# A chunked recurrence on VectorE: far contribution and reciprocal issued between partial sum and linear update, diagonal matrices made by GpSimd

## The diff under test

It does three things in the scan. (1) The matrices w_diag are made by GpSimd, one 4x4 matrix for each of the steps 0 to 5, as soon as w of that step is there; TensorE waits for each matrix by a new semaphore, diag_made, and VectorE's two hand-overs are gone. (2) The reciprocal is issued at step 3 between the partial sum and the linear update, and reads tau of step 2 (RHO_STEP 2). ScalarE's square and rho_diag stay at its step 3. (3) `take_far_back` of step 7 is issued ahead of the linear update of step 7; the wait for its completion stands after it, ahead of the slope product of step 7.

```diff
-    NEAR, BY_PE, HANDED = 8, 6, (4, 6)
+    NEAR, BY_PE = 8, 6
-    RHO_STEP = 3
+    RHO_STEP = 2
@@
         def parts_of(c):
-            return 4 * c - 2
+            return 2 * c - 2
@@ GpSimd
+            pool.wait_ge(mem_set, 1)
+            for c in range(NCH):
+                for u in range(BY_PE):
+                    if c >= 1:
+                        pool.wait_ge(slope_out, 2 * c - 1)
+                    pool.wait_ge(w_made, c * CH + u + 1)
+                    pool.tensor_scalar(w_diag[:, u, :], ident[0:B, 0:B], w[:, 0, u:u + 1], None, ALU.mult).then_inc(diag_made, 1)
             pool.wait_ge(rescaled, NCH)
@@ TensorE, far_rows
-                pe.wait_ge(slope_parts, parts_of(c) + 3)
+                pe.wait_ge(diag_made, c * BY_PE + 1)
+                if c >= 1:
+                    pe.wait_ge(slope_parts, parts_of(c) + 2)
@@
                 for u in range(BY_PE):
-                    if u == HANDED[0]:
-                        pe.wait_ge(slope_parts, parts_of(c) + 4)
+                    pe.wait_ge(diag_made, c * BY_PE + u + 1)
                     m = pe.matmul(far, w_diag[:, u, :], far_cells(c, u), start=False, stop=(u == BY_PE - 1))
@@ VectorE
-                def hand_over(lo, hi):
-                    shape = [B, hi - lo, B]
-                    tt(w_diag[:, lo:hi, :], w[:, 0, lo:hi].unsqueeze(2).to_broadcast(shape),
-                       ident[0:B, 0:B].unsqueeze(1).to_broadcast(shape), ALU.mult).then_inc(slope_parts, 1)
@@
                 def take_far_back():
                     dve.wait_ge(slope_kept, 2 * c + 1)
                     s = far_slopes(c)
                     counted(stt(s, far_cells(c, BY_PE), w[:, 0, BY_PE:BY_PE + 1], s, ALU.mult, ALU.add))
-                    dve.wait_ge(scan_chain, done)
@@
                 for t in range(CH):
+                    if t == RHO_STEP + 1:
+                        dve.reciprocal(rho[:, 2:3], tau[:, RHO_STEP:RHO_STEP + 1]).then_inc(rho_inverted, 1)
+                    if t == BY_PE + 1:
+                        take_far_back()
+                        far_at = done
                     add_linear(t)
                     if t == CH - 1:
                         break
                     if t == BY_PE + 1:
-                        take_far_back()
+                        dve.wait_ge(scan_chain, far_at)
                     turn_slopes(t)
-                    if t == HANDED[0] - 1:
-                        hand_over(0, HANDED[0])
-                    if t == HANDED[1] - 1:
-                        hand_over(*HANDED)
-
-                    if t == RHO_STEP:
-                        dve.reciprocal(rho[:, 2:3], tau[:, RHO_STEP:RHO_STEP + 1]).then_inc(rho_inverted, 1)
```

More of the change, by code:

```diff
@@ L261, in seq_postln_kernel @@
             sem, "kv_prods_done products_done slope_parts slope_out slope_kept scan_chain y_made w_made T_made tau_made".split())
-        partial_made, slope_ready, rescaled, rho_inverted, rho_made, rho_out, rho_kept, mem_scaled, wT_done, wT_kept = map(
-            sem, "partial_made slope_ready rescaled rho_inverted rho_made rho_out rho_kept mem_scaled wT_done wT_kept".split())
+        diag_made, partial_made, slope_ready, rescaled, rho_inverted, rho_made, rho_out, rho_kept, mem_scaled, wT_done, wT_kept = map(
+            sem, "diag_made partial_made slope_ready rescaled rho_inverted rho_made rho_out rho_kept mem_scaled wT_done wT_kept".split())
         w_rows_made, mem_added, mem_set, root_made, ggT_done, ggT_kept, cross_done, cross_kept, xw_made = map(
```

## The program it belongs to

```
def step(M, kv):
    k_t, v_t = kv
    v_pred = einsum('bf,bfd->bd', k_t, M)
    surprise = norm(v_t - v_pred)
    M = M + eta_c * surprise * (k_t outer v_t)
    return (_ln2(M), None)          # (M - mean) * rsqrt(var + 1e-5), over both axes of M
```

## Where the time went without the edit

| | |
|---|---|
| median of 3 runs | 1486.1 us (1486.07 to 1487.14) |
| profiled execution | 1486.25 us, span 1484.4 us |
| VectorE busy | 1023.4 us (69%), 5224 instructions |
| ScalarE busy | 830.6 us (56%), 2661 instructions |
| TensorE matmul busy | 1125.4 us (76%), 8846 instructions |
| GpSimd busy | 357.9 us (24%), 363 instructions |
| the scan | about 614 to 1295 us, some 21 us a chunk |

### Profiler output for the unedited kernel

The page is one execution under the profiler, slowest core; times in us unless marked ns, Lnnn a source line. Parts: engine busy times, 40 slices in busy tenths (PEclk is TensorE's granted clock), DMA queues, the critical chain, the costliest instruction groups (busy, mean ns, idle before and its releaser), DMA issues.

```text
span 1484.4 us, 29667 instructions
## 1 busy us (share of the span) xinstructions
PE 1125.4 (76%) x8846; PEld 734.7 (49%) x8846; DVE 1023.4 (69%) x5224; ACT 830.6 (56%) x2661; POOL 357.9 (24%) x363
## 2 busy tenths in 40 slices
PE   6998998998998997056655666556665566589996
PEld 3665665666666776033333333333333333268995
DVE  3555555556545555699999998999998989854344
ACT  3555555565642443066666666666666666634552
POOL 4765676666742001000000000000000000014214
PEclk9999999999999997555555555555555555589999
DMA  4000000000000111250000000000000000002211
GB/s 179 1 2 1 1 1 2 1 1 1 1 8 1 39 40 48 62 194 9 9 9 9 7 9 8 9 7 9 9 8 9 7 9 8 3 1 68 82 52 50
DMA packets 54991, 36.29 MB, mean 24 GB/s; under 512 B 31392, under 2 KB 50728, under 8 KB 54064
## 3 DMA queue, kind: packets, MB, share of 16 engines
q1 hardware_dynamic: 52336, 30.94, 7.2%
q0 software_dynamic: 1536, 3.15, 0.7%
q10 hardware_dynamic: 960, 0.31, 0.2%
HBM read 18.91 MB, written 13.97 MB: 22 GB/s over the span
## 4 chain that ended last, share of the span: by engine, by line
DVE 42%; PE 12%; issue 4%; ACT 1%; DMA 1%; SPq 1%; DVEq 0%; ACTq 0%; POOLq 0%; POOL 0%
DVE level L1245 13%; DVE partial L1245 8%; DVE slope L1245 6%; DVE y L1245 5%; DVE step_w L1245 5%; PE bank L1033 2%; PE bank L1048 2%; PE bank L993 2%; PE bank L1004 2%; PE bank L879 1%; PE bank L885 1%; DVE prods L1245 1%; DVE xw L1533 1%; DVE x_rows L1245 0%; DVE tab L1242 0%
## 5 line engine op out<-in xcount | busy, mean ns | idle before, releaser
L503 POOL TENSOR_SCALAR probs<-probs,row_stats 128x512 f32<-128x512 f32 (+3 forms) x256 | 273.5, 1083 | 144.7 <-DVE row_stats L1258 144.6
L1756 ACT ACTIVATE probs<-masked,row_stats 128x512 f32<-128x512 f32 (+3 forms) x256 | 141.5, 554 | 166.3 <-DVE row_stats L1151 165.5
L1873 ACT ACTIVATE w<-level,y 4x2 f32<-4x2 f32 x512 | 151.2, 295 | 145.1 <-DVE y L1245 126.8
L1885 ACT ACTIVATE tau<-w,partial,slope 4x1 f32<-4x1 f32 x480 | 185.1, 386 | 51.9 <-DVE partial L1245 9.6
L541 POOL TENSOR_TENSOR rho<-level,neg_half 4x1 f32<-4x1 f32 x1 | 0.5, 537 | 690.6 <-DVE level L1528 690.6
L851 PE MATMUL bank<-kg_all,mem 64*128 64x32 f32 x248 | 59.3, 400 | 108.9 <-ACT mem L1857 108.9
L1245 DVE SCALAR_TENSOR_TENSOR level<-slope,w,partial 4x36 f32<-4x36 f32 (+15 forms) x512 | 116.9, 228 | 26.9 <-DVE partial L1245 3.5
L1245 DVE SCALAR_TENSOR_TENSOR slope<-now,w,slope 4x80 f32<-4x80 f32 (+14 forms) x512 | 131.0, 256 | 1.5 <-issue 0.3
L1245 DVE SCALAR_TENSOR_TENSOR partial<-now,step_w,level 4x36 f32<-4x36 f32 (+15 forms) x512 | 116.7, 228 | 19.3
L1151 DVE CUSTOM_DVE_ANT_0 masked<-bank,mask 128x512 f32<-128x512 f32 (+3 forms) x256 | 115.0, 486 | 7.6 <-PE bank L616 6.5
L616 PE MATMUL bank<-qk_pair 64*128 64x256 f32 (+3 forms) x512 | 106.5, 493 | 13.2 <-DVE row_stats L1151 12.3
(11 more groups left out here) (324 smaller groups left out, 2370.6 us busy)
## 6 DMA issues: line engine op xcount, KB each, us to landing
scratch_gram<-gram SPq DMA_DIRECT2D x3, 768.0 KB, 3.8
weights<-in_W SPq DMA_DIRECT2D x2, 1024.0 KB, 12.8
gg_rows<-scratch_g SPq DMA_DIRECT2D x128, 4.0 KB, 1.6
gg_rows<-scratch_gm SPq DMA_DIRECT2D x128, 4.0 KB, 1.6
vv_rows<-scratch_vt SPq DMA_DIRECT2D x128, 8.0 KB, 1.7
weights<-in_we SPq DMA_DIRECT2D x1, 2048.0 KB, 9.1
spare<-in_we SPq DMA_DIRECT2D x1, 2048.0 KB, 13.8
scratch_y<-vT_all SPq DMA_DIRECT2D x8, 256.0 KB, 2.3
```

The source lines that it names most:

```text
L503: pool.tensor_scalar(probs[:, i % SLOTS, hh, 0:W], probs[:, i % SLOTS, hh, 0:W], row_stats[:, i % 8, hh, 2:3], None, ALU.mult).then_inc(pr ...
L1756: act.activation(probs[:, i % SLOTS, hh, 0:W], masked[:, i % 2, hh, 0:W], ACT.Exp, bias=row_stats[:, i % 8, hh, 0:1], scale=-1.0, accum_ou ...
L1873: act.activation(w[:, :, t:t + 1], level[:, 2 * t + 1:2 * t + 2].unsqueeze(1).to_broadcast([B, 2, 1]), ACT.Sqrt, bias=y[:, t:t + 1], scale ...
L1885: act.activation(tau[:, t + 1:t + 2], w[:, 0, t:t + 1], ACT.Sqrt, bias=partial[:, new:new + 1], scale=slope[:, half, t, new:new + 1]).then ...
```

## Timing with the edit

Run time went down by 0.67%.

The changed kernel takes 1475.9 us (median of 4 runs, 1474.59 to 1476.83), the kernel before 1486.31 beside it (4 runs). The ratio is 0.9933, 95% interval 0.9919 to 0.9947: 10.4 us or 0.7% faster. The profiled execution took 1474.59 us, its span is 1472.8 (before 1484.4). The forecast was 1473.6.

A forecast was written before the change was run, and what follows sets the result against it. VectorE's chain of waits in the scan was taken to bound the kernel. Gains of 0.15 + 0.07 + 0.03 + 0.20 = 0.45 us a chunk, times 32, 14.4 us, less 1.9 for GpSimd, gave 1473.6 us, range 1469 to 1479.

The forecast's parts named there:

- the chain as the price list: VectorE's chain of waits in a chunk: an instruction taken off saves its piece of the chain, less than its duration.
- the hand-overs' 0.08 and 0.07: VectorE's making of w_diag at steps 3 and 5; removing both was to gain 0.15 us a chunk.
- Reciprocal and ScalarE's wait: At step 3: reciprocal free in the gap, gain 0.07 us; ScalarE's 0.23 us wait for it gone, gain 0.03 a chunk.
- The far product: Step 7, moved ahead of the linear update: 0.13 us stays exposed (0.08 to 0.20), gain 0.20 us a chunk.
- GpSimd as a producer: GpSimd's six matrices a chunk, 0.29 us each, would be in time, with 0.7 us to spare before step 7's w.
- GpSimd as a neighbour: Six GpSimd instructions a chunk meet VectorE's linear updates and may delay them; cost taken as 1.9 us in all.
- c: Delay of VectorE's chain by one GpSimd instruction, taken as 0.01 us; range 0 to 0.03 within the forecast.
- the break-even of 0.075: The delay per GpSimd instruction, 14.4 us over 192 instructions, above which the change would make the kernel slower.
- The first one: Port rival: GpSimd keeps VectorE out at linear updates of steps 0 to 5; full form 0.26 us each, 1521.6, chance 0.05.
- the milder form: Port rival with VectorE kept out for part of each GpSimd instruction: 0.10 us each, 1490.9 us, chance 0.10.
- the second rival: GpSimd is kept out by VectorE; last matrix a step later, step 7's linear update late: 8 us, 1481.6, chance 0.06.
- The third: The gap ahead of the linear update hides neither reciprocal nor far product; only 5.8 us gained, 1482.2, chance 0.06.

The follow-up runs named there:

- gaps_only: The changed kernel without its GpSimd part: VectorE makes the matrices as before, reciprocal and far product stay in the gap; 1478.1 us.
- first_in_gap: gaps_only with the first hand-over (steps 0 to 3) moved into the gap of step 4, the second left behind step 5's slope product; 1474.41 us.
- all_gaps: gaps_only with both hand-overs moved into the gaps between partial sum and linear update of steps 4 and 6; 1478.34 us.
- one_wait: The changed kernel with GpSimd waiting for slope_out only ahead of the first of its six products, not of each; 1473.59 us.
- The six settings: The changed kernel with six more GpSimd instructions a chunk, at steps 8 to 13, each setting a 4x4 tile to zero; 1474.93 us.

## Afterwards

### Why the prediction was right, and where not

*What bounds the kernel, and the chain as the price list.* Right. For the hand-overs' 0.08 and 0.07 the medians give 0.09 (step 3, 1.214 in gaps_only against 1.126 in first_in_gap) and 0.08 (step 5, 1.163 in gaps_only against 1.086 in all_gaps), although the instructions are 0.15 long.

*Reciprocal and ScalarE's wait.* Forecast 0.07 + 0.03, found 0.09 at step 3. Of this the gap ahead of the linear update of step 4 went from 0.30 to 0.27 as forecast.

*The far product.* Forecast gain 0.20, found 0.23: 0.10 exposed, not 0.13. Its completion wait cost nothing, as worked out.

*GpSimd as a producer.* Right: 302 ns, in time. all_gaps shows that the slack was larger than the forecast's, though less than 0.75 us beyond the old arrival.

*GpSimd as a neighbour.* This is the step that failed, "I take c = 0.01, since 4x4 is nearest to 128x4". The changed kernel pays 0.02, 0.02, 0.03, 0.03 and 0.01 at steps 1 to 5 (changed against one_wait) and nothing at step 0, where the product starts 0.46 ahead of the linear update: 0.11 a chunk, or 0.09 by the shortest chunks, so 0.015 to 0.018 an instruction, 3.0 to 3.6 us in place of 1.9. The number is inside the range that was kept and far from the break-even of 0.075, so the sign stood. But the reasoning behind it was thin: the row with GpSimd's power beside four VectorE instructions has another form of VectorE instruction and another phase, and c turned out to be no property of the GpSimd instruction. The same product costs VectorE nothing when it starts 0.01 ahead of the linear update, 0.02 to 0.03 when it starts 0.05 behind, and 0.01 to 0.02 when it starts 0.063 behind. The forecast put the start 0.07 after w, ahead of the linear update; it was 0.16, behind it, because of the second wait in the loop, which stood in the diff and wasn't costed.

*The sum.* The moved pieces gave what was forecast: one_wait, where GpSimd costs VectorE nothing, has its shortest chunk at 20.20 against 20.65 of before, 0.45. With c in it 0.39 us a chunk was forecast (0.45 less 0.06), 0.36 found; the difference is c. 32 x 0.36 = 11.5 us, against 10.4 between the medians and 11.6 between the two profiled spans. The last us lies within what moves between executions.

*The rivals.* None happened at its price. The first one's sign did show, longer linear updates beside GpSimd, but at 0.015 to 0.018 us an instruction against its 0.26 in full (1521.6) and 0.10 in the milder form (1490.9); even a product 0.63 us long costs 0.04. GpSimd was held up too, by some 0.05 us in one_wait, but no matrix came a step later, as the second rival had it. The third is excluded by the linear update of step 3, still 0.27 behind its partial sum.

The Trainium skill, page "SBUF — State Buffer", section "Who interferes with whom", has the second of the two to start wait for the whole of the first. These runs agree that a VectorE instruction with two SBUF inputs and a GpSimd product can meet, but not with the rest: nobody waits for an instruction's length, and it need not be the second that pays. With GpSimd 0.01 to 0.02 ahead it is GpSimd's own product that is longer (0.31 to 0.34 us), with GpSimd 0.05 behind it is VectorE's (266 ns against 238), and at 0.063 behind it is GpSimd's product and VectorE's next instruction. The page also says that GpSimd instructions which only write don't contend with VectorE's of two SBUF inputs. The six settings, at no cost, don't test it, since products at the same steps cost nothing either. What exactly is being shared in the 0.05 us that matter isn't settled by these runs; they show only that start time and size decide.

### What to carry to other kernels

Where an instruction must wait for its predecessor's result, a short independent one can be issued in between for nothing, up to what the chain's own latency leaves (here 0.14 and 0.16 us long for nothing, 0.28 us long for 0.10); price it by its piece of the chain, not by its duration, and check which later engine was counting on its old place. Work given to another engine is not free because that engine is idle: look at which of its instructions start just behind one of the critical engine, and take waits that have long been met out of its loop, since they move its start. Where the earlier start then falls has to be read from the trace: here 0.05 us behind became 0.01 ahead. And compare by step distances in the trace when the effect is a few tenths of a per cent and the parts ahead wander by 5 us.

### What the hardware showed that was not expected

A wait that has long been met, ahead of the one that matters, makes a GpSimd instruction start 0.16 us after its releaser and not 0.09; three of them, 0.19. A 4x4 product of GpSimd takes 284 to 348 ns, some 0.29 at step 0, far from the linear update, and 0.31 to 0.34 beside a VectorE instruction that starts 0.01 to 0.02 us after it; a VectorE update of 4x30 takes 238 ns, and 266 when GpSimd starts 0.05 us into it, but its old length again when GpSimd starts 0.063 us into it.
